# Four small moves of loads and waits in an eight-core attention and expert-layer kernel

## The chip, the cores and the metric

The kernel runs on all 8 cores of one Trainium2 chip. Each core takes one of the 8 sequences of the batch; the cores exchange nothing. The metric is the device time in microseconds of the slowest core. Engines are named as in the profile: PE (TensorE), PEld (its weight load), DVE (VectorE), ACT (ScalarE), POOL (GpSimd), SP (SyncE); SPq and POOLq are their DMA queues.

## The reference

For each sequence X of 4096 tokens by 1024 features:

```python
Q = xpos(X @ W_Q); K = xpos(X @ W_K, downscale=True); V = X @ W_V
p = softmax(Q @ K.T) * 0.9 ** abs(n - m)
x = layernorm(X + p @ V)
# 8 experts, the best 2 per token, gates from a softmax over the two logits
c = combine(top2(x @ router_w + router_b))
for e in range(8):
    y = relu(x @ W1[e] + b1[e]) @ W2[e] + b2[e]
    out += y * c[:, e]
out = layernorm(x + out)
```

W1[e] is 1024 by 4096 and W2[e] 4096 by 1024. The softmax is taken over all 4096 keys, but the factor 0.9 to the power of the distance makes far keys vanish, and the kernel keeps only a band of 384 keys on either side in the product with V.

## The kernel before

The instructions of every engine are recorded by a small scheduler, `Sched.emit`, in the order in which the Python code runs; each engine works through its own list in order. A step names what it reads and writes, and the scheduler adds the semaphore waits that follow. A wait stands at the head of its step, so all that is queued behind it on that engine waits too. T, V and S count the finished groups of PE and the steps of DVE and ACT. `dma` records a load or store on the queue of the engine that it names ("sync" is SP, "gpsimd" is POOL); loads with a cast from float32 to bfloat16 are on POOL.

The work has three stages.

**Stage 1, K and V (lines 290 to 356).** The tokens come in 8 slabs of 512 (`xsl`, two buffers). For each slab and each of 4 pairs of row blocks, PE makes two blocks of K into psA, ACT copies them to kf, and DVE rotates them into kt with four products and two sums; PE also makes 128 tokens of V into psA2 or psB in turn, and DVE copies them to v. W_K lies in the first half of `w0_s`, W_V in the second. `PH_BAR0` is the state of T, V and S at the end of the stage.

**Stage 2, attention (lines 371 to 617).** First the load of W_Q to `wqb_s` is issued on POOL; this buffer lies where W_K lay. `tile_dmas(t)` loads the tokens of a query tile of 128 (xq on POOL; the tables cqs and sqs and the residual rows xr on SP). The loop over t then runs, for tile t: `qproj` (64 small products on PE), `qf_evac` and `rot_q` (copies on ACT and DVE, the rotation on DVE); for tile t - 1 `transp`, `pv` and `ln_x2`; for tile t four times `squarter`, `max_q`, `exp_q`: the scores of a quarter of 1024 keys, their maximum (negated) on DVE and their exponential on ACT. `x2transp(t - 1)` stands between the second and the third quarter. `softmax_tail(t)` closes the tile: the minimum of the four negated maxima (in three steps, through `s1_s`), the four differences, a small exponential on ACT, the sum and its reciprocal, and then the band of probabilities `pb_s`, in one step for each quarter that the band touches. `transp` turns the chunks of 128 columns of `pb_s` on PE into psT, from where ACT copies them.

**Stage 3, experts (lines 619 to 812).** The tokens are taken in 4 blocks s of 1024. In each block the 8 experts run in order, each in 4 groups g of 1024 hidden features, 32 groups to a block. A group is a first half (8 times 16 products of x2ts and w1g into psA and psA2, relu on ACT to h) and a second half (8 token chunks, 16 products of h and w2g into psB, which DVE adds to acc, scaled by the gate). `wg_dma` loads w1g and w2g on POOL into two slots; the call for group gi + 1 stands in group gi and waits until PE has finished with the slot, that is with group gi - 1. With g = 0 an expert also has its bias row: `b2r` (one partition, 1024 numbers, two buffers) is loaded, PE spreads it over 128 partitions as a product with a row of ones, half by half through psC, and DVE copies each half to `b2b_s`. psC is one buffer, so PE's second half waits for the copy of the first. These two products stand on PE ahead of the group's first half. In the last group of a block `final_ln` runs on DVE and ACT for each token chunk and SP stores the result. At the start of a block SP issues the load of the next block's x2ts and of this block's x2ks; the bias row is on SP too. `router` makes the gates; for block 0 at its start, for the others in the middle of the block before.

Of the kernel before, what the change touches and what calls it, by code (L numbers as in the profile page):

```python
# [11 lines left out]
ALU = mybir.AluOpType  # L12
# [9 lines left out]
NE = 8  # L22
# [130 lines left out]
def build(taps=()):  # L153
# [19 lines left out]
    b2_d = nc.dram_tensor("b2", [NE, D], F32, kind="ExternalInput").ap()  # L173
# [123 lines left out]
    for tb in range(8):  # L297
        xslab_dma(tb % 2, tb)
        for pr in range(4):
            idx = tb * 4 + pr  # L300
            csl = idx % 2
            dma("sync", f"cs{csl}", cs_s[csl][:, 0:512],
                ck_d[pr * 128:(pr + 1) * 128, tb * 512:(tb + 1) * 512],
                writes=[f"cs{csl}"])
            dma("sync", f"cs{csl}", cs_s[csl][:, 512:1024],
                sk_d[pr * 128:(pr + 1) * 128, tb * 512:(tb + 1) * 512],
                writes=[f"cs{csl}"])
            for half, do in ((0, pr), (1, pr + 4)):
                for di in range(DC):
                    mm(psA[:, half * 512:(half + 1) * 512],  # L310
                       w0_s[:, di * D + do * 128: di * D + do * 128 + 128],
                       xsl_s[tb % 2][:, di * 512:(di + 1) * 512],
                       start=(di == 0), stop=(di == DC - 1),
                       reads=["w0", f"xsl{tb % 2}"], writes=[f"psA.{half}"],
                       inc=(di == DC - 1))
            for half in range(2):
                S.emit("scalar",
                       lambda e, o=kf_s[:, half * 512:(half + 1) * 512],
                              i=psA[:, half * 512:(half + 1) * 512]: e.copy(o, i),
                       reads=[f"psA.{half}"], writes=[f"kf.e{half}"])  # L320
            tc = idx
            tc4 = pr
            pk = "psA2" if tc % 2 == 0 else "psB"
            ps = psA2 if tc % 2 == 0 else psB
            for di in range(DC):
                lhsT = xsl_s[tb % 2][:, di * 512 + tc4 * 128: di * 512 + tc4 * 128 + 128]
                for nb in range(2):
                    mm(ps[:, nb * 512:(nb + 1) * 512], lhsT,
                       w0_s[:, DC * D + di * D + nb * 512:
                            DC * D + di * D + (nb + 1) * 512],  # L330
                       start=(di == 0), stop=(di == DC - 1),
                       reads=["w0v", f"xsl{tb % 2}"],
                       writes=[f"{pk}.0", f"{pk}.1"] if nb == 0 and di == 0 else
                              [f"{pk}.{nb}"],
                       inc=(di == DC - 1 and nb == 1))
            S.emit("vector", lambda e, o=v_s[tc][:], i=ps[:]: e.tensor_copy(o, i),
                   reads=[f"{pk}.0", f"{pk}.1"], writes=[f"v{tc}"])
            ke, ko = kf_s[:, 0:512], kf_s[:, 512:1024]
            t1, t2 = kf_s[:, 1024:1536], kf_s[:, 1536:2048]
            Ct, St = cs_s[csl][:, 0:512], cs_s[csl][:, 512:1024]  # L340
            colr = slice(tb * 512, (tb + 1) * 512)
            S.emit("vector", lambda e, o=t1, a=ke, b=Ct: e.tensor_mul(o, a, b),
                   reads=["kf.e0", f"cs{csl}"], writes=["kf.t1"])
            S.emit("vector", lambda e, o=t2, a=ko, b=St: e.tensor_mul(o, a, b),
                   reads=["kf.e1", f"cs{csl}"], writes=["kf.t2"])
            S.emit("vector", lambda e, o=kt_s[pr][:, colr], a=t1, b=t2:
                   e.tensor_sub(o, a, b),
                   reads=["kf.t1", "kf.t2"], writes=[f"kt{pr}"])
            S.emit("vector", lambda e, o=t1, a=ko, b=Ct: e.tensor_mul(o, a, b),
                   reads=["kf.e1", f"cs{csl}"], writes=["kf.t1"])  # L350
            S.emit("vector", lambda e, o=t2, a=ke, b=St: e.tensor_mul(o, a, b),
                   reads=["kf.e0", f"cs{csl}"], writes=["kf.t2"])
            S.emit("vector", lambda e, o=kt_s[pr + 4][:, colr], a=t1, b=t2:
                   e.tensor_add(o, a, b),
                   reads=["kf.t1", "kf.t2"], writes=[f"kt{pr + 4}"])
# [10 lines left out]
    if "dbg_v" in tap_aps:  # L366
# [3 lines left out]

    dma("gpsimd", "gw", wqb_s[:].rearrange("p (c n) -> p c n", n=D),
        wq_d.rearrange("(c p) n -> p c n", p=128), writes=["wqb"],
        waits=PH_BAR0)

    def tile_dmas(t):
        slot = t % 2
# [85 lines left out]
    def exp_q(t, q):  # L462
# [6 lines left out]
               reads=[f"{pk}.0", f"{pk}.1", f"mq.{q}"],  # L469
               writes=[f"exp.{q}", f"zq.{q}"])  # L470

    def softmax_tail(t):
        a, b, mn = s1_s[:, 0:1], s1_s[:, 1:2], s1_s[:, 2:3]
        S.emit("vector", lambda e, o=a, x=mq_s[:, 0:1], y=mq_s[:, 1:2]:
               e.tensor_tensor(o, x, y, ALU.min),
               reads=["mq.0", "mq.1"], writes=["s1.0"])
        S.emit("vector", lambda e, o=b, x=mq_s[:, 2:3], y=mq_s[:, 3:4]:
               e.tensor_tensor(o, x, y, ALU.min),
               reads=["mq.2", "mq.3"], writes=["s1.1"])
        S.emit("vector", lambda e, o=mn, x=a, y=b: e.tensor_tensor(o, x, y, ALU.min),  # L480
               reads=["s1.0", "s1.1"], writes=["s1.2"])
        for q in range(4):
            S.emit("vector", lambda e, o=dq_s[:, q:q + 1], x=mn, y=mq_s[:, q:q + 1]:
                   e.tensor_sub(o, x, y), reads=["s1.2", f"mq.{q}"], writes=[f"dq.{q}"])
        S.emit("scalar", lambda e, o=eq_s[:], i=dq_s[:]: e.activation(o, i, AF.Exp),
               reads=["dq.0", "dq.1", "dq.2", "dq.3"], writes=["eq"])
        t4, zz, rz = s1_s[:, 4:8], s1_s[:, 8:9], s1_s[:, 9:10]
        S.emit("vector", lambda e, o=t4, x=zq_s[:], y=eq_s[:]: e.tensor_mul(o, x, y),
               reads=["zq.0", "zq.1", "zq.2", "zq.3", "eq"], writes=["s1.47"])
        S.emit("vector", lambda e, o=zz, i=t4: e.reduce_sum(o, i, axis=AX),  # L490
               reads=["s1.47"], writes=["s1.8"])
        S.emit("vector", lambda e, o=rz, i=zz: e.reciprocal(o, i),
               reads=["s1.8"], writes=["s1.9"])
        S.emit("vector", lambda e, o=rq_s[:], i=eq_s[:], s=rz:
               e.tensor_scalar(o, i, s, None, op0=ALU.mult),
               reads=["eq", "s1.9"], writes=["rq"])
        lo, hi = win_chunks(t)
        k0 = lo * 128
        goff = BAND - (t * 128 - k0)
        segs = []  # L500
        for q in range(4):
            s0 = max(k0, q * 1024)
            s1e = min(hi * 128, (q + 1) * 1024)
            if s0 < s1e:
                segs.append((q, s0, s1e))
        for q, s0, s1e in segs:
            S.emit("vector",
                   lambda e, o=pb_s[:, s0 - k0: s1e - k0],
                          x=exp_s[:, s0:s1e], s=rq_s[:, q:q + 1],
                          gg=g_s[:, goff + (s0 - k0): goff + (s1e - k0)]:  # L510
                   e.scalar_tensor_tensor(o, x, s, gg, op0=ALU.mult, op1=ALU.mult),
                   reads=[f"exp.{q}", "rq", "g"], writes=["pb"])

    def transp(t):
        lo, hi = win_chunks(t)
        nw = hi - lo
        for i in range(nw):
            S.emit("tensor",
                   lambda e, o=psT[:, i * 128:(i + 1) * 128],
                          x=pb_s[:, i * 128:(i + 1) * 128], idn=id_s[:]:  # L520
                   e.transpose(o, x, idn),
                   reads=["pb", "id"], writes=["psT"], inc=(i == nw - 1))
        for i in range(nw):
            S.emit("scalar",
                   lambda e, o=pt_s[i][:], x=psT[:, i * 128:(i + 1) * 128]: e.copy(o, x),  # L525
                   reads=["psT"], writes=[f"pt{i}"])
# [69 lines left out]
    for t in range(NQ + 1):  # L596
# [8 lines left out]
        if t < NQ:  # L605
            squarter(t, 0)
            max_q(t, 0)
            exp_q(t, 0)
            squarter(t, 1)
            max_q(t, 1)  # L610
            exp_q(t, 1)
        if t >= 1:
            x2transp(t - 1)
# [105 lines left out]
    for s_ in range(NS):  # L719
# [13 lines left out]
        for ei, (e_, g) in enumerate(gseq):  # L733
            gi = s_ * NGI + ei
            slot = gi % 2
            if ei == NGI // 2 and s_ + 1 < NS:
                router(s_ + 1)
            if gi == 0:
# [10 lines left out]
                wg_dma(nx[0], nx[1], (gi + 1) % 2)  # L749

            if g == 0:
                se = s_ * NE + e_
                dma("sync", f"b2r{e_ % 2}", b2r_s[e_ % 2][0:1, :], b2_d[e_:e_ + 1, :],
                    writes=[f"b2r{e_ % 2}"])
                for nb in range(2):
                    mm(psC[:], ones_s[0:1, :],
                       b2r_s[e_ % 2][0:1, nb * 512:(nb + 1) * 512],
# [113 lines left out]
```

How the kernel before makes its waits and increments, by code:

```python
                def _(e):  # L825
                    for ws, fn, incs in steps:
                        for s, v in ws:
                            e.wait_ge(sems[s], v)
                        inst = fn(e)
                        for s, v in incs:
                            inst.then_inc(sems[s], v)
```

## Time and profile before

| what | us |
|---|---|
| median of the three runs shown | 9872.86 |
| lowest and highest of them | 8720.78, 10051.36 |
| the profiled execution | 8724.81 |
| its span on the slowest core (core 4) | 8723.3 |
| PE busy in it | 8161.8 |
| DVE busy | 2733.3 |
| ACT busy | 1546.1 |

All durations below come from the profiled execution, whose eight cores lie between 8700.8 and 8723.3 us. The span is the time from the first to the last instruction of a core. Busy times of engines overlap, so they don't add up to the span.

### The profile page before, as it was taken

Reading aid. Unit: us, or ns where it says so; the run is one execution under the profiler, and the core shown is the slowest. Engines: PE = TensorE matmul, PEld = TensorE weight load, DVE = VectorE, ACT = ScalarE, POOL = GpSimd, SP = SyncE. Lnnn points to the kernel's source line nnn. Section 1 sums busy time; section 2 is a strip of 40 time slices with the busy share of each in tenths; the row PEclk is TensorE's granted clock in tenths of the full one; section 3 lists DMA queues with packets and bytes.
Section 4 is the critical chain, followed back from the end, with each engine's and each line's share of the span. In section 5 each row is a group of like instructions: output and inputs, shape, how many; then the busy total and the mean of one; then the engine's idle time right before and its main releaser. Section 6 shows DMA issues by size and latency. Waiting matters only on the chain.

```text
span 8723.3 us, 98605 instructions; the slowest of 8 cores (8700.8 to 8723.3 us)
## 1 busy us (share of the span) xinstructions
PE 8161.8 (94%) x38420; PEld 3741.2 (43%) x39164; DVE 2733.3 (31%) x4786; ACT 1546.1 (18%) x2197; POOL 262.9 (3%) x304
## 2 busy tenths in 40 slices
PE   7788869998999989998999799998999899999999
PEld 3344434444444434444444344444444344444444
DVE  5566632222222222222222222223222322222223
ACT  1233321111111111111111111111111111111111
POOL 0000000000000000000000000000000000000000
PEclk9899989999999999999999899999999999999999
DMA  5333354443444444443444545544544444444442
GB/s 114 76 72 72 68 106 71 75 78 68 72 74 78 74 96 73 78 75 63 75 78 72 102 68 77 76 72 66 78 72 73 89 76 77 71 75 78 73 73 58
DMA packets 411527, 667.76 MB, mean 77 GB/s; under 512 B 75937, under 2 KB 117026, under 8 KB 411074
## 3 DMA queue, kind: packets, MB, share of 16 engines
q0 software_dynamic: 312000, 559.98, 40.1%
q1 hardware_dynamic: 99074, 101.44, 3.8%
q8 instruction: 322, 5.28, 0.2%
q14 instruction: 131, 1.07, 0.0%
HBM read 1187.78 MB, written 33.55 MB: 140 GB/s over the span
## 4 chain that ended last, share of the span: by engine, by line
PE 88%; DVE 5%; issue 3%; DMA 2%; ACT 1%; SPq 0%; DVEq 0%; POOL 0%; ACTq 0%; POOLq 0%
PE psA L277 47%; PE psB L277 40%; DMA b2r<-b 1%; PE psC L277 1%; DVE acc L806 1%; DMA xsl<-xt 1%; ACT exp_s L468 0%; DVE v_s L707 0%; DVE qt_s L431 0%; DVE bst_s L542 0%; DVE rsc_s L425 0%; DMA cs<-ck 0%; DMA xq<-xt 0%; DVE bst_s L545 0%; DVE b2b_s L762 0%
## 5 line engine op out<-in xcount | busy, mean ns | idle before, releaser
L277 PE MATMUL psA<-x2ts,w1g 128*128 128x512 bf16 x16058 | 3601.3, 384 | 19.2 <-issue 2.5
L277 PE MATMUL psB<-w2g,h 128*128 128x512 bf16 x16050 | 3559.3, 380 | 56.9 <-DVE acc L806 39.3
L806 DVE SCALAR_TENSOR_TENSOR acc<-psB,c_s,acc 128x512 f32<-128x512 f32 x2048 | 1537.6, 751 | 5257.0 <-PE psB L277 5229.8
L277 PEld LDWEIGHTS psA<-x2ts,w1g 128*128 128x128 bf16 x16384 | 1616.1, 99 | 2009.9 <-issue 120.9
L277 PEld LDWEIGHTS psB<-w2g,h 128*128 128x128 bf16 x16384 | 1601.7, 98 | 1993.6 <-issue 112.0
L779 ACT ACTIVATE h<-psA,b_s 128x1024 bf16<-128x1024 f32 x1024 | 1141.0, 1114 | 6011.6 <-PE psA L277 6011.6
L277 PE MATMUL psA<-kt,qt_s 128*128 128x512 bf16 x2015 | 454.8, 381 | 50.5 <-DVE qt_s L431 26.9
L277 PEld LDWEIGHTS psA<-kt,qt_s 128*128 128x128 bf16 x2048 | 196.8, 98 | 293.7 <-issue 76.1
L799 DVE SCALAR_TENSOR_TENSOR acc<-b2b_s,c_s,acc 128x1024 f32<-128x1024 f32 x224 | 286.0, 1277 | 3.6 <-DVE b2b_s L762 0.9
L277 PE MATMUL psC<-b2r,ones_s 1*128 1x512 f32 x128 | 91.3, 800 | 151.1 <-DMA b2r<-b 109.9
L271 POOL DMA_DIRECT2D w1g<-w x128 | 112.1, 875 | 3862.7 <-PE psA L277 3767.9
L459 DVE TENSOR_REDUCE mq_s<-psA 128x1 f32<-128x1024 f32 x128 | 156.7, 1225 | 208.4 <-PE psA L277 206.6
L271 POOL DMA_DIRECT2D w2g<-w x128 | 112.1, 876 | 3422.1 <-PE psB L277 3341.4
L468 ACT ACTIVATE exp_s<-psA,mq_s 128x1024 bf16<-128x1024 f32 x128 | 142.1, 1110 | 178.0 <-DVE mq_s L459 106.0
L277 PE MATMUL psA<-xsl,w_s 128*128 128x512 bf16 x502 | 117.7, 385 | 53.1 <-DMA xsl<-xt 49.8
L277 PE MATMUL psB<-xq,wqb_s 128*128 128x128 bf16 x2048 | 121.2, 221 | 30.9 <-DMA xq<-xt 30.9
L277 PE MATMUL psB<-v,pt 128*128 128x512 bf16 x393 | 117.6, 462 | 27.9 <-ACT pt L525 20.8
L277 PEld LDWEIGHTS psB<-xq,wqb_s 128*128 128x128 bf16 x2048 | 118.6, 99 | 38.7 <-issue 31.4
L277 PEld LDWEIGHTS psC<-b2r,ones_s 1*128 1x128 f32 x128 | 21.9, 213 | 194.1 <-issue 194.1
L277 PEld LDWEIGHTS psA<-xsl,w_s 128*128 128x128 bf16 x512 | 50.5, 99 | 115.5 <-issue 57.5
L277 PE MATMUL psC<-rwb_s,x2ts 128*128 128x8 bf16 x256 | 11.3, 168 | 93.6 <-DVE lg_s L664 72.3
L762 DVE COPY b2b_s<-psC 128x512 f32<-128x512 f32 x64 | 44.2, 691 | 157.2 <-PE psC L277 157.2
(76 smaller groups left out, 1416.2 us busy)
## 6 DMA issues: line engine op xcount, KB each, us to landing
w1g<-w POOLq DMA_DIRECT2D x128, 2048.0 KB, 16.5
w2g<-w POOLq DMA_DIRECT2D x128, 2048.0 KB, 15.8
xr<-xtok SPq DMA_DIRECT2D x32, 512.0 KB, 3.9
out<-outst SPq DMA_DIRECT2D x32, 512.0 KB, 2.6
cs<-ck SPq DMA_DIRECT2D x32, 256.0 KB, 3.3
xsl<-xt POOLq DMA_DIRECT2D x8, 1024.0 KB, 13.4
cs<-sk SPq DMA_DIRECT2D x32, 256.0 KB, 2.9
cqs<-cq SPq DMA_DIRECT2D x32, 256.0 KB, 3.7
```

The lines of the kernel that those rows point to most:

```text
L271: return S.emit(eng, lambda e, o=out, i=in_: e.dma_start(out=o, in_=i), reads=reads, writes=writes, waits=waits, dma_sem=sem)
L277: e.matmul(o, l, r, start=st, stop=sp),
L459: e.reduce_max(o, i, axis=AX, negate=True),
L468: e.activation(o, i, AF.Exp, bias=b, accum_out=z),
L762: e.tensor_copy(o, i), reads=["psC"], writes=["b2b"])
L779: e.activation(o, i, AF.Relu, bias=b),
L799: e.scalar_tensor_tensor(o, i, s, o, op0=ALU.mult, op1=ALU.add),
L806: e.scalar_tensor_tensor(o, i, s, o, op0=ALU.mult, op1=ALU.add),
```

## The change

It has four parts. First, the load of W_Q waits for the last PE group that reads W_K (`wk_free`, taken in the last step of the last slab) and no longer for `PH_BAR0`; the wait for `PH_BAR0` falls to the xq load behind it. Second, the minimum of the first two maxima moves out of `softmax_tail` into `min01`, which stands behind `max_q(t, 1)`. Third, the band `pb_s` is tracked by quarters (`pb.0` to `pb.3`), so each transpose waits for the quarter of its chunk alone. Fourth, the load of the bias row b2r is issued on POOL, ahead of the `wg_dma` of the next group, and no longer on SP; the very first one carries the wait `PH_BARA` for the end of stage 2.

```diff
+            if tb == 7 and pr == 3:
+                M["wk_free"] = S.mark("T")
...
     dma("gpsimd", "gw", wqb_s[:].rearrange("p (c n) -> p c n", n=D),
         wq_d.rearrange("(c p) n -> p c n", p=128), writes=["wqb"],
-        waits=PH_BAR0)
+        waits=[("T", M["wk_free"])])
...
+    def min01(t):
+        S.emit("vector", lambda e, o=s1_s[:, 0:1], x=mq_s[:, 0:1], y=mq_s[:, 1:2]:
+               e.tensor_tensor(o, x, y, ALU.min),
+               reads=["mq.0", "mq.1"], writes=["s1.0"])
+
     def softmax_tail(t):
         a, b, mn = s1_s[:, 0:1], s1_s[:, 1:2], s1_s[:, 2:3]
-        S.emit("vector", lambda e, o=a, x=mq_s[:, 0:1], y=mq_s[:, 1:2]:
-               e.tensor_tensor(o, x, y, ALU.min),
-               reads=["mq.0", "mq.1"], writes=["s1.0"])
...
-                   reads=[f"exp.{q}", "rq", "g"], writes=["pb"])
+                   reads=[f"exp.{q}", "rq", "g"], writes=[f"pb.{q}"])
+        M[("pbsegs", t)] = [(q, s0 - k0, s1e - k0) for q, s0, s1e in segs]
...
+            qkeys = [f"pb.{q}" for q, a, bnd in segs
+                     if a < (i + 1) * 128 and bnd > i * 128]
...
-                   reads=["pb", "id"], writes=["psT"], inc=(i == nw - 1))
+                   reads=qkeys + ["id"], writes=["psT"], inc=(i == nw - 1))
...
             max_q(t, 1)
+            min01(t)
             exp_q(t, 1)
...
+            if g == 0:
+                se = s_ * NE + e_
+                dma("gpsimd", f"b2r{e_ % 2}", b2r_s[e_ % 2][0:1, :], b2_d[e_:e_ + 1, :],
+                    writes=[f"b2r{e_ % 2}"],
+                    waits=PH_BARA if s_ == 0 and e_ == 0 else ())
...
             if g == 0:
-                se = s_ * NE + e_
-                dma("sync", f"b2r{e_ % 2}", b2r_s[e_ % 2][0:1, :], b2_d[e_:e_ + 1, :],
-                    writes=[f"b2r{e_ % 2}"])
```

How the lists of the engines change is seen at three places. On POOL, where stage 1 ends, the load of W_Q is wqb_s; xsl are the slabs before it and xq the query tokens behind it:

```order
 L271 DMA xsl_100<-xt 128x8x512 [waits sem_T,sem_xsl0]
 L271 DMA xsl_101<-xt 128x8x512 [waits sem_T,sem_xsl1]
-L271 DMA wqb_s<-wq 128x8x1024 [waits sem_S,sem_T,sem_V]
-L271 DMA xq_106<-xt 128x8x128
+L271 DMA wqb_s<-wq 128x8x1024 [waits sem_T]
+L271 DMA xq_106<-xt 128x8x128 [waits sem_S,sem_T,sem_V]
 L271 DMA xq_107<-xt 128x8x128
```

The order is the same; the wait for ACT and DVE has moved from wqb to the first xq.

On SP, where block 0 ends and block 1 begins, before the change; out are the last stores of block 0, x2ts the tokens of block 2, x2ks the residual of block 1, b2r the bias rows of the experts 0, 1 and 2:

```order
L271 DMA out<-outst_157 128x1024 [waits sem_S]
L271 DMA x2ts_127<-x2t_s 128x8x1024 [waits sem_T,sem_x2tsl0]
L271 DMA x2ks_s<-x2k_s 128x8x1024 [waits sem_V,sem_x2ks]
L271 DMA b2r_147<-b 1x1024 [waits sem_b2r0]
L271 DMA b2r_148<-b 1x1024 [waits sem_b2r1]
L271 DMA b2r_147<-b 1x1024 [waits sem_T,sem_b2r0]
```

and the same place of SP after it:

```order
L271 DMA out<-outst_157 128x1024 [waits sem_S]
L271 DMA x2ts_127<-x2t_s 128x8x1024 [waits sem_T,sem_x2tsl0]
L271 DMA x2ks_s<-x2k_s 128x8x1024 [waits sem_V,sem_x2ks]
L271 DMA out<-outst_156 128x1024 [waits sem_S]
L271 DMA out<-outst_157 128x1024 [waits sem_S]
```

The eight bias rows of a block are gone from SP; behind x2ks the stores of block 1 follow at once.

On POOL after the change, from the last xq load of stage 2 into the first weight loads of stage 3 (before it, w1g_158 stood first and carried the five waits); w1g and w2g are the weights of a group, in slots 158 and 160 or 159 and 161:

```order
L271 DMA xq_107<-xt 128x8x128 [waits sem_T,sem_xq1]
L271 DMA b2r_147<-b 1x16x64 [waits sem_S,sem_T,sem_V,sem_x2kw,sem_x2tw]
L271 DMA w1g_158<-w 128x8x1024
L271 DMA w2g_160<-w 128x8x1024
L271 DMA w1g_159<-w 128x8x1024
L271 DMA w2g_161<-w 128x8x1024
L271 DMA w1g_158<-w 128x8x1024 [waits sem_T,sem_w1g0]
L271 DMA w2g_160<-w 128x8x1024 [waits sem_T,sem_w2g0]
```

The bias row of expert 0 heads the weights. Each later one stands between the w2g load of its own expert's first group and the w1g load of the group after, which is issued one group ahead of its use.

## Rows read from the trace of the kernel before

**Rows 1.** The chain that ended last, by line, from the page:

```profile
PE psA L277 47%; PE psB L277 40%; DMA b2r<-b 1%; PE psC L277 1%; DVE acc L806 1%; DMA xsl<-xt 1%; ACT exp_s L468 0%; DVE v_s L707 0%; DVE qt_s L431 0%; DVE bst_s L542 0%; DVE rsc_s L425 0%; DMA cs<-ck 0%; DMA xq<-xt 0%; DVE bst_s L545 0%; DVE b2b_s L762 0%
```

**Rows 2.** List of waits: us in total, times, longest.

```profile
PE psC L277 <- DMA b2r<-b: 109.9, 4, 32.5
```

**Rows 3.** Timeline, first block change: start, us, engine, line, what [idle before].

```profile
3080.68 3.61 PE L277 MATMUL psB<-w2g,h 128*128 128x512 bf16 x15 [2.09 <-DVE acc L806]
...
3091.09 0.16 DVE L558 SCALAR_TENSOR_TENSOR s_s<-mv_s,s_s 128x1 f32<-128x1 f32 x1 [0.70 <-ACT s_s L555]
...
3096.60 24.52 SPq L271 DMA_DIRECT2D b2r<-b  x3
...
3115.74 2.04 PE L277 MATMUL psC<-b2r,ones_s 1*128 1x512 f32 x2 [31.44 <-DMA b2r<-b]
3117.88 0.69 DVE L762 COPY b2b_s<-psC 128x512 f32<-128x512 f32 x1 [26.63 <-PE psC L277]
```

**Rows 4.** Timeline, second and third block change.

```profile
4975.44 0.16 DVE L558 SCALAR_TENSOR_TENSOR s_s<-mv_s,s_s 128x1 f32<-128x1 f32 x1 [0.70 <-ACT s_s L555]
...
5003.29 0.69 DVE L762 COPY b2b_s<-psC 128x512 f32<-128x512 f32 x1 [27.69 <-PE psC L277]
...
6862.60 0.16 DVE L558 SCALAR_TENSOR_TENSOR s_s<-mv_s,s_s 128x1 f32<-128x1 f32 x1 [0.70 <-ACT s_s L555]
...
6885.40 0.69 DVE L762 COPY b2b_s<-psC 128x512 f32<-128x512 f32 x1 [22.64 <-PE psC L277]
```

**Rows 5.** Timeline, start of stage 3.

```profile
1175.10 0.88 POOL L271 DMA_DIRECT2D w1g<-w  x1 [94.84 <-DMA x2t_s<-x2t_t]
...
1185.90 49.82 SPq L271 DMA_DIRECT2D b2r<-b  x3
...
1217.74 0.23 DVE L701 SCALAR_TENSOR_TENSOR c_s<-oh_s,s_s 128x8 f32<-128x8 f32 x1
...
1232.49 0.69 DVE L762 COPY b2b_s<-psC 128x512 f32<-128x512 f32 x1 [14.52 <-PE psC L277]
```

**Rows 6.** DMA issues of the page: count, KB each, us to landing.

```profile
w2g<-w POOLq DMA_DIRECT2D x128, 2048.0 KB, 15.8
```

**Rows 7.** Landing of the first two w1g loads, then of w2g.

```profile
DMA to landing us min/median/max: 27.0/44.9/62.8
...
DMA to landing us min/median/max: 46.1/59.2/72.3
```

**Rows 8.** Timeline, end of stage 1 and start of stage 2.

```profile
269.85 3.62 PE L277 MATMUL psA<-xsl,w_s 128*128 128x512 bf16 x15
...
282.98 0.88 POOL L271 DMA_DIRECT2D wqb_s<-wq  x1 [59.83 <-DVE kt L354]
...
307.81 5.40 PE L277 MATMUL psB<-xq,wqb_s 128*128 128x128 bf16 x64 [30.89 <-DMA xq<-xt]
```

**Rows 9.** DMA issues between 270 and 320 us: us to landing last.

```profile
wqb_s<-wq POOLq DMA_DIRECT2D x1, 2048.0 KB, 21.1
```

**Rows 10.** Landing of the seven xq loads issued from 270 to 420 us.

```profile
DMA to landing us min/median/max: 4.5/4.6/24.4
```

**Rows 11.** Timeline, the tail of one attention tile.

```profile
467.86 0.15 DVE L475 TENSOR_TENSOR s_s<-mq_s 128x1 f32<-128x1 f32 x1
...
468.57 0.37 DVE L484 TENSOR_TENSOR dq_s<-s_s,mq_s 128x1 f32<-128x1 f32 x4
469.05 0.19 ACT L468 ACTIVATION_READ_ACCUMULATOR exp_s<-psA,mq_s 128x1 f32 x1
469.14 0.20 ACT L485 ACTIVATE eq_s<-dq_s 128x4 f32<-128x4 f32 x1
...
470.57 1.47 DVE L511 SCALAR_TENSOR_TENSOR pb_s<-exp_s,rq_s,g_s 128x768 bf16<-128x768 bf16 x2
470.79 0.87 POOL L271 DMA_DIRECT2D xq<-xt  x1 [25.40 <-PE psB L277]
...
472.19 0.55 PE L521 MATMUL psT<-id_s,pb_s 128*128 128x128 bf16 x7 [2.01 <-DVE pb_s L511]
```

More of the change, by code:

```diff
@@ L505, in softmax_tail @@
                 segs.append((q, s0, s1e))
-        for q, s0, s1e in segs:
+        for si, (q, s0, s1e) in enumerate(segs):
             S.emit("vector",
@@ L516, in transp @@
         nw = hi - lo
+        segs = M[("pbsegs", t)]
         for i in range(nw):
+            qkeys = [f"pb.{q}" for q, a, bnd in segs
+                     if a < (i + 1) * 128 and bnd > i * 128]
             S.emit("tensor",
```

## The prediction

> **What bounds the kernel now.** I read the chain that ended last first: 87% of the span is two groups of matrix products on PE, and no other engine has over 5% [rows 1]. So only time in which PE stands still can be won. The list of waits, read for PE as the waiting engine, shows where: 109.9 us in four waits on the load of b2r [rows 2], to which the timeline adds one of 30.9 us on the load of xq [rows 8]. All 32 experts load b2r, but only four loads make PE wait: one at the start of the expert stage and one where each of the blocks s = 1, 2, 3 begins. The rest of the reading is the timeline around these five places and the tail of one attention tile.
>
> At the first block change PE starts its last product group at 3080.68 and ends it at 3084.29. The last VectorE step of the final LayerNorm starts at 3091.09. Only at 3096.60 does the SP queue get to b2r, as it stands behind the output stores and the loads of x2ts and x2ks (2 MB each by their shapes); PE has the row at 3115.74, 31.44 us after its last product, and VectorE begins the copy of the first half to b2b at 3117.88 [rows 3]. Changes two and three look the same [rows 4]. At the start of the expert stage SP issues b2r at 1185.90, behind three such loads, and the copy starts at 1232.49, though the router's last VectorE step began at 1217.74 [rows 5].
>
> **The change, part by part.** *b2r on the POOL queue.* At a block change POOL now issues b2r straight behind w2g of the first group of the new block, while PE is still one group earlier. One group lasts (1885.39 − 33.59) / 32 = 57.9 us, from the distance of the copies in rows 5 and 3 less the gap from 3084.29 to 3117.88. A w2g load lands 15.8 us after its issue [rows 6], so b2r, a 4 KB load behind it, should land some 17 us into those 57.9 and have about 40 to spare. What is late next is VectorE: PE's second bias product overwrites psC and so waits for the copy of the first half, and that copy is queued on VectorE behind the whole final LayerNorm. That last LayerNorm step lasts 0.16 us and the copy does not read what it makes; I take 0.10 from its start to the copy's (0.2 would take 0.3 us from the sum). The copy then begins at 3091.19, 4975.54 and 6862.70, in place of 3117.88, 5003.29 and 6885.40 [rows 3, 4]. PE needs the same second product after the copy in both kernels, so its start moves as the copy does:
>
> 26.69 + 27.75 + 22.70 = 77.1 us.
>
> PE would still stand for some 10 us at each change: 6.9 for LayerNorm after 3084.29, then the copy and the second product. If the bias load were never late, that remainder would be the floor of this edit.
>
> *The first block.* b2r now heads the four weight loads on POOL, issued from 1175.10 on; it moves each back by one issue. The copy is then free behind the router, at about 1217.85: 1232.49 − 1217.85 = 14.6 us. What could be late in its place are the weights. Of the first two w1g loads one lands 27.0 us and one 62.8 us after issue, of w2g 46.1 and 72.3 [rows 7]; taking the shorter as the first, w1g is there at 1175.10 + 27.0 = 1202.1, before PE wants it at about 1221, and w2g one issue later at 1222, before the second half of the group at about 1249. The bounds are 10 and 15.
>
> *The bias loads taken from SP.* The other 28 made no wait of PE; on SP they leave the queue to the output stores, which are off the chain. POOL gets 32 more issues. Neither is on the path: 0, with b2r's landing time as the cover; what it costs if the cover fails is the third rival.
>
> *wqb earlier.* The load of W_Q waits no more for the whole first stage but for the last product that reads W_K. That product group starts at 269.85 and lasts 3.62, so it ends at 273.47; the issue stood at 282.98 [rows 8]. With 0.2 us for the wake-up the issue moves by 9.3 us. PE waited 30.89 us and began at 307.81 when xq, issued after wqb on the same queue, had landed. wqb took 21.1 us to land [rows 9]; a weight load of the same size takes 15.8 [rows 6], so here it shares the DMA engines with the loads that SP issues at the same barrier. xq itself still waits for that barrier. If both keep their rate and only start earlier, 9.3 us are won. The best case is wqb at 15.8 undisturbed (273.7 + 15.8 = 289.5) and xq 3 us behind it, 15 us won; the worst is that xq, whose issue does not move, lands as late as now behind SP's loads: 0. An xq load alone lands in 4.5 [rows 10], which speaks for the upper half. I take 9.5.
>
> Here a rule of the Trainium skill speaks against the change. The later xq loads, issued from POOL beside VectorE's work (one at 470.79 inside a run that lasts from 470.57 for 1.47) [rows 11], land in 4.6 us at the median [rows 10]. The page SBUF — State Buffer, section Who interferes with whom, says that a DMA issued from GpSimd waits for its descriptors while VectorE runs a copy or cast in its two-port modes. wqb would now be issued beside VectorE's last rotations and one cast. By the rule its gain could fall to nothing, 8630 instead of 8621; by the rows it stays.
>
> *min01.* One VectorE operation of 0.15 us leaves the tail of each of 32 tiles for a place where VectorE waits for PE. At the tail it started at 467.86, and the chain behind it runs through ScalarE: the differences start at 468.57 and last 0.37, so they are done at 468.94, while ScalarE reads out the accumulator from 469.05 and takes the small exponential that needs them only at 469.14 [rows 11]. So 0 to 32 × 0.15 = 4.8; I take 0.
>
> *pb by quarters.* In a tile whose band lies in two quarters PE may transpose the first quarter's chunks while VectorE still makes the second. These are tiles 5 to 10, 13 to 18 and 21 to 26, with 6, 5, 4, 3, 2, 1 chunks in the first quarter: 63 in all. Seven transposes take 0.55 us [rows 11], 0.079 each: at most 63 × 0.079 = 5.0. VectorE's own sequence, copies and rotation of the next tile, does not move, and PE meets it soon after. The range is 0 to 5; I take 2.5, the middle.
>
> The sum: 77.1 + 14.6 + 9.5 + 2.5 = 103.7. The profiled execution took 8724.81 us (its span 8723.3): 8724.8 − 103.7 = 8621.1. It stands 4 us above the lowest of the three runs shown and 1148 below their median, 9872.86. The forecast is for an execution like the profiled one: **8621 us**, 1.2% less.
>
> **The rivals.** *A: another wait takes half of the place of b2r at the block changes*, such as a weight load delayed by the two 2 MB loads that SP issues just then. For it: those loads fill the DMA engines after each change. Against it: the weights of the new block's first group were issued a group earlier. Half of 77.1 is kept: 8724.8 − 38.6 − 26.6 = 8660.
>
> *B: b2r is early only in the order, and its load still ends after the change of block.* For it: rows 5 show what a queue behind large loads can do. Against it: the 40 us to spare. Then only the other three parts are won: 8724.8 − 26.6 = 8698.
>
> *C, slower: POOL's queue delivers in order, and the bias row lands too late for every expert.* The place is PE's first bias product of each expert after the first, 31 of them; it decides when a row lands more than 57.9 us after its issue, and costs more than is won from 57.9 + 103.7 / 31 = 61.2 on. For it: the last w2g of the start landed after 72.3 us [rows 7]. Against it: four loads were queued there at once, one afterwards, with 15.8 us. At 72.3 the price is 31 × 14.4 = 446: 8621 + 446 = 9067. Here the Trainium skill says the same of order: the page DMA: Bandwidth & Descriptors, section Queues, rings and completion order, has each DMA engine take a row's ring in order and turn between rows. It gives C its mechanism; no row before shows a small load behind weights on POOL.
>
> *D: the load waits behind something and nothing changes* (the change does not do what it says): 8725 less the 2.5 of pb, 8722.
>
> **How the numbers follow.** The forecast gets 0.85, A 0.06, B 0.04, C 0.02, D 0.03. Its own range: the unknown terms together can give 1 + 5.5 + 4.8 + 2.5 = 14 more, and 4.6 + 9.5 + 2.5 = 17 less; with some ten us for how executions differ, 8597 to 8648. To leave out no more than 2 in 10 I let it reach A: 8595 to 8662. A measurement of this kernel can tell about 2% from no change, 174 us. Faster by more needs more than PE's waits hold: 0.02. Slower by more is C: 0.02. Within 2%: 0.96.
>
> **What would show it.** In the profile after, the wait of PE for b2r must be gone from the list of waits, and a wait of PE's bias product for VectorE's copy of b2b must have grown to about 4 × 8 us. The first product of a new block must follow the last of the old by about 10 us in place of 36. The wait for xq must be about 21 in place of 30.9. The waits for pb_s should shrink by tenths of a us per two-quarter tile, and the tail's start-to-start times in VectorE stay. The prediction is wrong if a wait for b2r stands anywhere, if wqb lands later than 295, or if PE waits for w1g or w2g.

## The result and the profile after

| | before | after |
|---|---|---|
| profiled execution | 8724.81 | 8613.92 |
| span, slowest core | 8723.3 | 8612.3 |
| median of all runs | 8819.04 (10 runs) | 9625.36 (9 runs) |
| lowest to highest | 8720.78 to 10051.36 | 8613.92 to 10241.88 |

In five of the ten runs before and six of the nine after, the cores of one die or both took longer (after, at a granted clock of 0.80 to 0.94 in place of 0.976), and the ratio of the two kernels leaves those runs out. It is 0.9896, with a 95% interval from 0.9857 to 0.9934: about 1% less, which by the 2% line is no change. The forecast's own ratio, 8621 / 8724.8 = 0.9881, lies inside. The profiled execution gained 110.9 us, where 103.7 had been forecast. The recorded time after, the median 9625.36, lies far above the range of 8595 to 8662.

The chain that ended last no longer holds the load of b2r, which stood third in [rows 1]; in the page of the changed kernel it begins:

```profile
PE psA L277 48%; PE psB L277 41%; PE psC L277 1%; DMA xsl<-xt 1%; DVE acc L817 1%; DVE mq_s L461 0%; DVE v_s L716 0%; ACT exp_s L470 0%; DVE qt_s L433 0%; DVE rsc_s L427 0%; DVE bst_s L550 0%; DVE rsc_s L430 0%; DVE qf_s L415 0%; DVE b2b_s L773 0%; DVE bst_s L553 0%
```

The list of waits of PE after the change (total us, times, longest) has no row for b2r either, in place of the 109.9 of [rows 2], and none for w1g or w2g:

```profile
PE psT L529 <- DVE pb_s L515: 52.3, 40, 4.9
...
PE psC L277 <- DVE b2b_s L773: 49.7, 32, 6.7
...
PE psA L277 <- DVE qt_s L433: 36.9, 40, 1.9
...
PE psB L277 <- DMA xq<-xt: 17.6, 1, 17.6
```

What is late next at a block change is the copy to b2b, as forecast: its wait is 49.7 us now and its longest 6.7, and before it was

```profile
PE psC L277 <- DVE b2b_s L762: 32.4, 32, 1.7
```

The timeline of the first block change, which answers to [rows 3], shows why:

```profile
3047.64 3.61 PE L277 MATMUL psB<-w2g,h 128*128 128x512 bf16 x16 [2.09 <-DVE acc L817]
...
3051.19 1.12 PE L277 MATMUL psC<-b2r,ones_s 1*128 1x512 f32 x2
...
3058.04 0.16 DVE L566 SCALAR_TENSOR_TENSOR s_s<-mv_s,s_s 128x1 f32<-128x1 f32 x1 [0.70 <-ACT s_s L563]
3058.14 0.69 DVE L773 COPY b2b_s<-psC 128x512 f32<-128x512 f32 x1
...
3058.98 2.04 PE L277 MATMUL psC<-b2r,ones_s 1*128 1x512 f32 x2 [6.67 <-DVE b2b_s L773]
...
3060.95 1.46 PE L277 MATMUL psA<-x2ts,w1g 128*128 128x512 bf16 x3
```

The first bias product follows the last product of the old block at once. Its copy starts 0.10 us behind the start of the last small LayerNorm step, the second product behind the copy, and the first weight product of the new block at 3060.95. From the end of the old block (3047.64 + 3.61 = 3051.25) that is 9.70 us. The other two changes have 9.70 and 9.71. Before, the first weight product of the new block was

```profile
3120.70 19.66 PE L277 MATMUL psA<-x2ts,w1g 128*128 128x512 bf16 x82
```

which is 36.41 us after the old block's end at 3084.29; the other two changes had 37.45 and 32.40.

At the start of stage 3 the copy now runs right behind the router's last step [rows 5]:

```profile
1157.31 0.52 POOL L271 DMA_DIRECT2D b2r<-b  x1 [94.97 <-DMA x2t_s<-x2t_t]
...
1199.59 0.23 DVE L710 SCALAR_TENSOR_TENSOR c_s<-oh_s,s_s 128x8 f32<-128x8 f32 x1
1199.73 0.68 DVE L773 COPY b2b_s<-psC 128x512 f32<-128x512 f32 x1
```

and at the start of stage 2 wqb is issued before the V products have ended [rows 8]:

```profile
268.09 3.62 PE L277 MATMUL psA<-xsl,w_s 128*128 128x512 bf16 x16
...
271.54 3.62 PE L277 MATMUL psB<-w_s,xsl 128*128 128x512 bf16 x16
...
272.25 0.88 POOL L271 DMA_DIRECT2D wqb_s<-wq  x1 [50.87 <-PE psA L277]
...
292.73 6.38 PE L277 MATMUL psB<-xq,wqb_s 128*128 128x128 bf16 x64 [17.57 <-DMA xq<-xt]
```

The stretches between these points, on each kernel's slowest core in its profiled execution (core 4 before, core 0 after), account for the whole gain:

| stretch | before | after | gain |
|---|---|---|---|
| start to the end of the last V product | 276.92 | 275.16 | 1.8 |
| PE's wait for the first xq | 30.89 | 17.57 | 13.3 |
| first query projection to the first POOL issue of stage 3 | 867.29 | 864.58 | 2.7 |
| that issue to the first weight product | 60.60 | 45.22 | 15.4 |
| three block changes | 106.26 | 29.11 | 77.2 |
| the four blocks between them | 7381.34 | 7380.66 | 0.7 |

They sum to 111.1, beside 111.0 between the spans. The cores of one kernel differ by several us in some of these rows. The medians of the eight cores are, before and after: 29.8 and 16.3 for the wait for xq, 867.8 and 863.2 for stage 2 (first query projection to first POOL issue of stage 3), 59.3 and 42.6 for the start of stage 3, 102.4 and 29.1 for the block changes.

### The profile page after: what moved, and what is told of

It reads as the page before. It is cut to its first block, busy times and chain, and to the rows that moved or that the text cites. A ratio compares the mean times of both kernels' runs of the same rounds, so it can differ in the third digit from the quotient of the medians.

```text
span 8612.3 us, 99324 instructions; the slowest of 8 cores (8595.1 to 8612.3 us)
## 1 busy us (share of the span) xinstructions
PE 8207.0 (95%) x39164; PEld 3739.9 (43%) x39164; DVE 2732.9 (32%) x4786; ACT 1544.9 (18%) x2197; POOL 280.0 (3%) x336
## 4 chain that ended last, share of the span: by engine, by line
PE 90%; DVE 5%; issue 2%; DMA 1%; ACT 1%; DVEq 0%; POOL 0%; ACTq 0%; SPq 0%; POOLq 0%
PE psA L277 48%; PE psB L277 41%; PE psC L277 1%; DMA xsl<-xt 1%; DVE acc L817 1%; DVE mq_s L461 0%; DVE v_s L716 0%; ACT exp_s L470 0%; DVE qt_s L433 0%; DVE rsc_s L427 0%; DVE bst_s L550 0%; DVE rsc_s L430 0%; DVE qf_s L415 0%; DVE b2b_s L773 0%; DVE bst_s L553 0%
## 5 line engine op out<-in xcount | busy, mean ns | idle before, releaser
L277 PE MATMUL psC<-b2r,ones_s 1*128 1x512 f32 x128 | 87.4, 768 | 61.5 <-DVE b2b_s L773 49.7
L277 PE MATMUL psB<-xq,wqb_s 128*128 128x128 bf16 x2048 | 122.2, 221 | 17.6 <-DMA xq<-xt 17.6
L277 PEld LDWEIGHTS psB<-v,pt 128*128 128x128 bf16 x424 | 44.0, 108 | 81.9 <-issue 50.7
```

The costliest lines, as they stand in the source:

```text
L277: e.matmul(o, l, r, start=st, stop=sp),
```

## The experiments

The theory was that each part pays in its own stretch and that the parts add up. The rivals were that they share their gain, and that what limits b2r is something other than its place in a queue. The first four kernels make one part of the change each.

**e1, the bias row on POOL alone**, on the kernel before:

```diff
+            if g == 0:
+                dma("gpsimd", f"b2r{e_ % 2}", ...)
             ...  # ahead of wg_dma of the next group
-                dma("sync", f"b2r{e_ % 2}", ...)
```

> The kernel before with the fourth part alone: b2r on POOL ahead of the next group's weights. Theory (the move of b2r makes nearly the whole gain: PE waits for the final LayerNorm on VectorE and no more for the load): the three block changes shrink from 36.4, 37.5 and 32.4 us (last product of a block to the first weight product of the next) to about 9.7 each, 77 us together, the start of stage 3 by 15; the span of a core falls by 92, from about 8717 to 8625. Rival (most of the gain came with the other parts, or the load is still late): a wait of PE for b2r is left and the span falls by less than 30.

It took 8657.65 us. Six cores stand at 8615 to 8628; the other two, at 8648 and 8656, had lost some 30 us in stage 1 already, which the edit does not touch. The timeline of core 0 at the first block change has the same gap as the changed kernel:

```profile
3062.99 3.61 PE L277 MATMUL psB<-w2g,h 128*128 128x512 bf16 x15 [2.09 <-DVE acc L808]
...
3074.34 2.04 PE L277 MATMUL psC<-b2r,ones_s 1*128 1x512 f32 x2 [6.68 <-DVE b2b_s L764]
3076.31 1.03 PE L277 MATMUL psA<-x2ts,w1g 128*128 128x512 bf16 x2
```

The next weight product starts at 3076.31, 9.71 us after 3066.60. The slowest of the six cores stands 95 us below the slowest before (8723.3), so this part alone brings some 95 us of the 111.

**e2, wqb alone.**

```diff
+            if tb == 7 and pr == 3:
+                M["wk_free"] = S.mark("T")
...
-        waits=PH_BAR0)
+        waits=[("T", M["wk_free"])])
```

> The kernel before with the first part alone: the load of W_Q waits for the last product that reads W_K. Theory (the load starts some 9 us earlier and then has the DMA engines to itself until the barrier): PE's wait ahead of the first query projection falls from 30.9 to 17 or 18 us, the span by 13. Rival 1 (only shifted): the wait is 21.5, the span falls by 9.4. Rival 2 (the issue beside VectorE's casts and rotations is held back until VectorE is idle): wqb begins to move no earlier than before and the wait stays near 30.

```profile
275.57 0.87 POOL L271 DMA_DIRECT2D wqb_s<-wq  x1 [50.87 <-PE psA L277]
...
294.27 1.97 PE L277 MATMUL psB<-xq,wqb_s 128*128 128x128 bf16 x17 [15.79 <-DMA xq<-xt]
```

In this timeline PE waits 15.79 us for xq, 15.1 less than before, and the kernel took 8707.25, 17.6 less. The part pays by itself, and more than the 9.5 forecast.

**e3, the band by quarters alone.**

```diff
-                   reads=[f"exp.{q}", "rq", "g"], writes=["pb"])
+                   reads=[f"exp.{q}", "rq", "g"], writes=[f"pb.{q}"])
...
-                   reads=["pb", "id"], writes=["psT"], inc=(i == nw - 1))
+                   reads=qkeys + ["id"], writes=["psT"], inc=(i == nw - 1))
```

> The kernel before with the third part alone: the band tracked by quarters. Theory (PE transposes the first quarter's chunks beside VectorE's second step): stage 2, from the first full block of scores to the first weight load of stage 3, is 855.2 us in the kernel before and becomes 852 (2 to 5 less); the waits of PE for pb_s fall from 60.7 to about 55. Rival (PE meets VectorE's rotation of the next tile anyway): stage 2 stays within 1 us of 855 and the waits for qt_s grow by what those for pb_s lose.

```profile
PE psT L525 <- DVE pb_s L511: 51.8, 40, 4.9
...
PE psA L277 <- DVE qt_s L431: 35.0, 37, 3.5
```

Before, the wait for the band was

```profile
PE psT L521 <- DVE pb_s L511: 60.7, 31, 4.9
```

so it fell by 8.9 us. The wait for the next tile's queries grew from 26.9 to 35.0 in the row of psA, while the same wait in the row of psB fell from 5.9 to 1.1. So a part of what the band loses comes back there. How much stays is better read from stage 2 as a whole: it took 861.6 to 864.0 us on the eight cores, against 866.6 to 868.4 on the eight cores of the kernel before, some 5 less. The kernel took 8715.48, 9.3 less. Which of the waits make up the 5 us is not shown.

**e4, the early minimum alone.**

```diff
+            min01(t)
             exp_q(t, 1)
```

> The kernel before with the second part alone: the first minimum taken between the maxima of the second and third quarter. Theory (the tail is held by the accumulator read-out on ScalarE and by the wait of the next minimum for the last maximum): stage 2 stays within 1 us of 855.2. Rival (the tail of each tile shortens by the removed step): 32 x 0.15 = 4.8 us less, 850.

On cores 0 to 3 of the profiled execution, whose granted clock of 0.97 is that of the kernel before (the others have 0.948 to 0.951), spans were 8702 to 8719, beside 8703 to 8721 on the same four cores before. Stage 2 took 867.0 to 870.1 us on them; e1 and e2, which leave stage 2 as it was, have 866.6 to 870.0. So there is neither a gain nor a loss to be seen. The wait for the band on core 1 stays where it was:

```profile
PE psT L523 <- DVE pb_s L513: 60.8, 31, 4.9
```

A value that is ready earlier wins nothing where another engine comes last, here ScalarE by [rows 11].

The parts add up. At the medians of the eight cores e1 wins 90 us at the block changes and the start of stage 3, e2 wins 14 in the wait for xq and e3 wins 5 in stage 2, 110 together; the changed kernel wins 108 in the same stretches. So the rival of a shared gain is out.

Two kernels ask what b2r's place in a queue is worth. **e5** is the changed kernel with the load on POOL moved behind the next group's weights:

```diff
-            if g == 0:
-                dma("gpsimd", f"b2r{e_ % 2}", ...)
...
                 wg_dma(nx[0], nx[1], (gi + 1) % 2)
+            if g == 0:
+                dma("gpsimd", f"b2r{e_ % 2}", ...)
```

> The changed kernel with one thing moved: b2r is issued on POOL behind the weight loads of the next group in place of ahead of them, so that it is issued when PE already wants it. Theory C (POOL's loads are taken in order, a small load waits for the 2 MB before it): each bias product waits about as long as a w2g load lands, 13 to 15 us, for 28 experts, and about 5 more at the three block changes: 400 to 480 us slower than the changed kernel, near 9030 to 9090. Rival (a small load passes the large one and lands in the 6.5 us of the very first one or less): 28 waits of 3 to 6 us, 80 to 170 slower, 8690 to 8780.

It took 9151.01 us, 537 more than the changed kernel. Some 45 of these lie in stage 1 of cores 2 and 3, the slowest, which the edit does not touch (their last V product ends at 315 and 319 us, on the other cores at 269 to 277). Cores 4 to 7 took 9078 to 9095 against 8595 to 8606 in the changed kernel, some 485 more, just above the 400 to 480 expected. PE's waits, and the landing of the 32 bias rows:

```profile
PE psC L277 <- DMA b2r<-b: 466.0, 29, 36.5
...
DMA to landing us min/median/max: 12.4/12.5/68.7
```

The same landing in the changed kernel:

```profile
DMA to landing us min/median/max: 6.5/12.6/13.6
```

This is rival C, a row that lands too late for every expert, made by hand. A row that is issued behind wg_dma shares its wait for the slot, so it starts when PE already wants it. PE then waits 14.3 to 15.9 us at each of 25 expert starts inside the blocks, 20.7 to 22.7 at the three block changes and 36.5 at the first expert. Only at the three starts behind the router's products is the row there in time. The longest landing, 68.7, is the first row, behind four weight loads; ahead of them, in the changed kernel, the shortest was 6.5. In both kernels all other rows stand behind one weight load and take about as long, 12.5 and 12.6 at the median. So in these rows the queue delivers a row after the loads ahead of it, and what kept the change from rival C is the group of lead alone.

**e6** leaves the rows on SP and only puts the first of each block ahead of the 2 MB loads:

```diff
     for s_ in range(NS):
+        dma("sync", "b2r0", b2r_s[0][0:1, :], b2_d[0:1, :], ...)
...
+                if e_ > 0:
                     dma("sync", f"b2r{e_ % 2}", ...)
```

> The kernel before with the bias row of expert 0 still on SP, but issued ahead of x2ts and x2ks at the start of each block. Theory (what made b2r late was its place in the queue: 6 us for the final LayerNorm and the output store that SP waits for, and 20 for the two 2 MB loads): the gap at a block change falls from 36.4 to about 16 (issue at the store of the last chunk, landing 2 to 4 us later, then the product and the copy), three times 20, and 14 at the start of stage 3: the span falls by 70 to 76, to about 8643. Rival (the DMA engines are full at that time whatever the order): the gap stays above 28 and the span falls by less than 30.

```profile
3079.08 0.26 SPq L271 DMA_DIRECT2D b2r<-b  x1
3079.49 0.38 SPq L271 DMA_DIRECT2D x2ts<-x2t_s  x1
...
3087.46 2.04 PE L277 MATMUL psC<-b2r,ones_s 1*128 1x512 f32 x2 [17.28 <-DMA b2r<-b]
```

It took 8669.88 us, a gain of 55, where 70 to 76 were expected: 40 at the three block changes, of the 77 that the change wins there, and 15 at the start of stage 3. From issue to product the row needed 8.4 us, against 19.1 before (3096.60 to 3115.74) [rows 3]. But it is issued 8.9 us after PE's last product (at 3087.46 − 17.28 = 3070.18), because on SP it still stands behind the store of the last chunk, for which ScalarE writes outst until 3078.52. So its place among the 2 MB loads makes about half of what the change wins at a block change. The rest is the wait behind the store and the landing. That 8.4 us is long because of the loads that fill the DMA engines beside it is my guess; no run shows that apart. A row issued a group ahead, as in the change, need not care.

The last three kernels go on from the changed one. **e7** makes the bias products of the next expert inside the group before, the halves apart:

```diff
-            if g == 0:
+            if gi == 0:
                 for nb in range(2):
-                    mm(psC[:], ones_s[0:1, :], ...)
+                    bias_half(0, nb)
...
+                if g == 3 and more and fc in (2, 5):
+                    bias_half(en, 0 if fc == 2 else 1)
```

(`bias_half(en, nb)` is the product and its copy; the row is loaded in group 1.)

> The changed kernel with the two bias products and copies of the next expert made one group ahead, in the fourth group of the expert before, one half between the second and third and the other between the fifth and sixth of its eight blocks of products; b2r is loaded in the second group. Theory (what is left at a block change is the wait of the second product for the copy behind the final LayerNorm, and at the other experts the same wait of about 0.7 us): PE goes on to the first weight product within about 0.5 us of the last product of a block, three times 9.2 = 27 us less, and the 49.7 us of waits for b2b fall to near 0, of which 21 lie outside the block changes; with less time at the lower clock after a gap some 3 to 8 more: 8555 to 8570 against 8614. Rival (PE then waits for something else at the change, such as psB or acc behind the LayerNorm): the gap goes but comes back in the second half of the group, and the time stays above 8590.

It took 8495.86, 118 less than the changed kernel and 60 less than any expectation. The timeline of a block change shows no gap, and then a wait of 2.57 for relu:

```profile
3022.75 3.61 PE L277 MATMUL psB<-w2g,h 128*128 128x512 bf16 x16 [0.40 <-DVE acc L826]
3026.20 7.07 PE L277 MATMUL psA<-x2ts,w1g 128*128 128x512 bf16 x32
3035.84 2.53 PE L277 MATMUL psA<-x2ts,w1g 128*128 128x512 bf16 x11 [2.57 <-ACT h L799]
```

Its list of waits has three of these waits, one at each block change, and one for b2b, that of the very first expert:

```profile
PE psA L277 <- ACT h L799: 6.0, 3, 2.6
...
PE psC L277 <- DVE b2b_s L737: 1.4, 1, 1.4
```

The three changes can give 29.1 less 6.0, 23. The other 95, over the 28 remaining expert starts, is 3.4 us each, more than the 0.94 that PE waits there for b2b. The changed kernel's windows around such a start (stretch and its length, busy us of PE, PEld, DVE, ACT and POOL with the number of instructions, granted clock, DMA share, GB/s) show where the rest goes:

```profile
1426.00:1428.00 2.00, 1.06 (x3) 0.29 (x2) 1.18 (x2) 0.00 (x0) 0.88 (x1) 1.00 0.00 0
1428.00:1430.00 2.00, 2.00 (x5) 0.43 (x4) 0.69 (x1) 0.00 (x0) 0.00 (x0) 0.53 0.86 55
1430.00:1432.00 2.00, 2.00 (x7) 0.66 (x5) 1.28 (x1) 0.00 (x0) 0.00 (x0) 0.50 1.07 177
1432.00:1434.00 2.00, 2.00 (x6) 0.70 (x5) 0.00 (x0) 0.00 (x0) 0.00 (x0) 0.50 1.11 207
1434.00:1436.00 2.00, 2.00 (x8) 0.80 (x7) 0.00 (x0) 0.37 (x1) 0.00 (x0) 0.77 1.12 212
1436.00:1438.00 2.00, 2.00 (x11) 0.91 (x10) 0.00 (x0) 0.75 (x1) 0.00 (x0) 1.00 1.12 212
```

and the timeline of the same place:

```profile
1425.49 1.12 PE L277 MATMUL psC<-b2r,ones_s 1*128 1x512 f32 x2
1427.55 1.50 PE L277 MATMUL psC<-b2r,ones_s 1*128 1x512 f32 x2 [0.94 <-DVE b2b_s L773]
1428.99 3.59 PE L277 MATMUL psA<-x2ts,w1g 128*128 128x512 bf16 x8
```

Two bias products with the short wait between them come first; then the granted clock, the third number from the end, falls to 0.50, the 1.2 GHz level, for some 6 us, in which PE is busy all the time. On core 0 of the changed kernel this happens, for 3 to 7 us each time, behind the pair at all 25 expert starts that lie neither at the beginning of a block nor behind the router's products. Is it the expert's start that does this (the weight change, the transfers beside it), or the pair? **e8** sets e7's two products side by side again, in the middle of a group:

```diff
-                if g == 3 and more and fc in (2, 5):
-                    bias_half(en, 0 if fc == 2 else 1)
+                if g == 3 and more and fc == 2:
+                    bias_half(en, 0)
+                    bias_half(en, 1)
```

> The kernel of e7 with both bias products side by side again, between the second and third block of the group, so that PE waits for the first copy between them (0.9 us) as in the changed kernel, about 3.2 us from the last weight product to the next. Theory (what e7 won outside the block changes is the clock: in the changed kernel it is granted at half for about 6 us after such a pause at an expert's start, and a pause of 3 us in the middle of a group does the same): the 31 pauses bring back 31 x (0.9 + about 2.5) = 100 us, the clock of the span falls from 0.986 to about 0.977, 8580 to 8605. Rival (the drop belongs to the start of a group, where the sums of the last one end, and not to the pause): only 31 x 0.9 = 28 come back, 8515 to 8530, clock near 0.986.

Six cores took 8578 to 8607 us. The other two, at 8631 and 8637, had lost some 45 us in stage 1, which the edit does not touch; the kernel's time is theirs, 8638.16. The windows of core 0 show the clock fall in the middle of a group too:

```profile
1370.00:1372.00 2.00, 1.66 (x5) 0.70 (x7) 0.59 (x2) 0.00 (x0) 0.00 (x0) 1.00 1.12 212
1372.00:1374.00 2.00, 2.00 (x7) 0.69 (x5) 0.14 (x1) 0.00 (x0) 0.00 (x0) 0.53 1.12 212
1374.00:1376.00 2.00, 2.00 (x7) 0.76 (x6) 0.00 (x0) 0.00 (x0) 0.00 (x0) 0.61 0.19 35
1376.00:1378.00 2.00, 2.00 (x11) 0.91 (x10) 0.00 (x0) 1.11 (x1) 0.00 (x0) 1.00 0.00 0
```

In e7 one product alone stands at this place, with the same transfers beside it (DMA share 1.11 to 1.13), and the clock stays at 1.00. So the pair, not its place, brings the clock down. **e9** makes only this cut: the changed kernel, with the second half three blocks further into the expert's first group.

```diff
             if g == 0:
-                for nb in range(2):
+                ...  # the first half alone
...
             for fc in range(8):
+                if g == 0 and fc == 3:
+                    mm(psC[:], ones_s[0:1, :], b2r_s[e_ % 2][0:1, 512:1024], ...)
+                    ...  # and its copy
```

> The changed kernel with one edit: the second bias product of an expert stands behind the third block of its first group in place of right behind the first product. Theory (pause and clock as in e8): PE pauses twice for 1.1 us in place of once for 3.2, does not wait for the copy, and goes on at a block change at once; the time is within 10 us of e7, 8490 to 8510, clock 0.985 or 0.986. Rival (the start of a group takes the clock down with any bias product there): the drop at each expert's start stays, only the waits of 49.7 us go: 8560 to 8570, clock near 0.978.

It took 8509.31. At a start like the one above, on core 4, the products stand alone:

```profile
1428.40 1.12 PE L277 MATMUL psC<-b2r,ones_s 1*128 1x512 f32 x2
1429.45 10.53 PE L277 MATMUL psA<-x2ts,w1g 128*128 128x512 bf16 x48
1439.92 1.12 PE L277 MATMUL psC<-b2r,ones_s 1*128 1x512 f32 x2
```

and the clock holds behind both of them, as it does at all such starts of this core:

```profile
1430.00:1432.00 2.00, 2.00 (x11) 0.87 (x9) 0.32 (x1) 0.00 (x0) 0.13 (x1) 1.00 0.55 54
...
1440.00:1442.00 2.00, 2.00 (x7) 0.71 (x8) 0.69 (x1) 1.11 (x1) 0.00 (x0) 1.00 1.01 190
```

Both kernels beat the change and the kernel before: e7 by 118 and 229 us, e9 by 105 and 215, each from its profiled execution, so without an interval. The eight cores lie at 8480 to 8494 us in e7, at 8490 to 8508 in e9 and at 8595 to 8612 in the changed kernel.

## Why the prediction was right, and where it failed

**Block changes, 77.1.** Measured 77.2, and 9.7 us remain where "some 10" were forecast, on all eight cores. The reading that VectorE's copy behind the last LayerNorm would be late next, 0.10 us after that step starts, held at all three (0.10, 0.10 and 0.11).

**Start of stage 3, 14.6.** Measured 15.4, just outside the bounds of 10 and 15. The first w1g landed 25.9 us after its issue at 1157.82, so at 1183.7, before PE wanted it. One sign was read wrongly: PE's wait for the copy was to grow to about 8 us at four places. It is 6.7 at the three block changes, but only 1.4 here, because the first bias product starts at 1197.08, while VectorE is still in the router's last steps.

**wqb, 9.5 of 0 to 15.** Mis-sized: 13.3, and 15.1 in e2. The issue moved by about what was forecast. Before, the last V product was

```profile
273.30 3.62 PE L277 MATMUL psB<-w_s,xsl 128*128 128x512 bf16 x16
```

so the issue at 282.98 stood 6.06 us behind its end; now it stands 2.91 ahead of it, 8.97 in all. But "if both keep their rate and only start earlier" did not hold. wqb landed in 18.6 us instead of 21.1 (16.7 in e2), and PE began 1.9 us behind that landing instead of 3.7: another 4.3. It landed at 290.85, before the 295 that was named as the limit.

The rule weighed there (the Trainium skill, SBUF — State Buffer, Who interferes with whom) is not put to the test by these runs. It speaks of copy, cast and tensor_scalar in the two-port modes. VectorE's steps in the window below are six products and sums of two tensors, for which the same section says that there is no such mode, and one cast out of psB, of which no row says in which mode it ran. The step beside a later xq load, which the prediction set against the rule [rows 11], is a product that makes pb_s, and no copy or cast either. What the windows of the changed kernel do show is that wqb moved beside VectorE's work:

```profile
275.00:280.00 5.00, 0.16 (x1) 0.00 (x0) 4.42 (x7) 0.00 (x0) 0.00 (x0) 0.78 0.95 136
```

VectorE is busy for 4.42 of these 5 us and the DMA share is 0.95. The part won 13.3 us, and the rival time of 8630 is out.

**pb and min01, 2.5 and 0.** Together 2.7 in stage 2 by the two slowest cores, 4.6 by the medians of all eight. Apart, e3 puts pb at about 5, the upper bound, and e4 puts min01 at nothing. So min01's 0 stood, and pb's 2.5, taken as the middle of its range, was half of what the part brings. That 2.7 comes so close to it is chance, by the cores that are compared.

**The rivals.** A and B would have left a wait for b2r or for weights, and there is none. D is out with the gain. C's condition did not come about: in the changed kernel a row lands 13.6 us after its issue at the latest (forecast 17), and the lead is 57.9. That a late row costs PE dearly e5 shows. That its 466 us of waits lie close to C's 446 is chance: C took a landing of 72.3 less a lead of 57.9, and e5 has landings of 12.5 and no lead. With the order that the Trainium skill states for a queue's ring (DMA: Bandwidth & Descriptors, Queues, rings and completion order) the trace agrees: a 4 KB bias row took 68.7 us behind four weight loads and 6.5 ahead of them.

**What failed** is the step that set the forecast beside the runs: "The forecast is for an execution like the profiled one". The text saw that the median of the runs shown stood 1148 us higher and gave no chance to it. Three of the nine runs after, 8613.92, 8614.63 and 8670.26, were of that kind, and the last of them lies 8 us above the range; the other six took 8891 to 10242 us. So the term that was mis-sized is "some ten us for how executions differ": they differ by up to 1628 us, and the median, 9625.36, lies 963 above the range. Why executions of one kernel differ by so much no run here shows; that stays open. The mechanism held, and the sum, 103.7 forecast and 110.9 measured, came within 7.2 us. Of these wqb's term makes 3.8 and the start of stage 3 makes 0.8; 2.5 lie in the two stretches that no part touches (1.8 and 0.7).

## What to carry to other kernels

When a small load gates a chain, issue it a stage ahead on a queue whose order gives it that lead, and check what is issued in front of it; the row that names the wait and the row of the queue's issue are enough to price it. After a wait is gone, look at the granted clock in the microseconds behind the place as well: two short products with a wait of 0.94 us between them cost over 3. A forecast for a kernel whose runs spread must give the spread a chance of its own. And compare a stretch over all cores before reading a few microseconds from one of them.

## What the runs showed of the hardware that was not expected

Two one-row float32 products (1.12 and 1.50 us), with a wait of 0.94 us between them, are followed by 3 to 7 us in which PE works at the 1.2 GHz level (granted clock 0.50 to 0.77 in 2 us windows of the changed kernel, 0.53 and 0.61 in e8). The change neither won nor lost by it: the pair stands in both kernels, and the four blocks took 7381.34 us before and 7380.66 after. The same two products 10 us apart leave the clock at the 2.4 GHz level (1.00 in e7 and e9). At 31 places the pair costs about 100 us: 8578 to 8607 on six cores of e8 against 8480 to 8494 in e7, which differ in nothing else. What in the pair the chip reacts to, the wait or the products, was not separated.
